# Multi-head attention scores by 32-partition row tiles, with the last half in two pieces, residuals opened behind the scores, and clock fillers tied to norm steps

### What does this kernel compute?

```python
x = ln(x + rotary_attention(x))                      # one head
x = ln(x + mha16(x, ctx, mask))                      # m0: 16 heads of 8
x = ln(x + (ffn0 := one_head_attention_then_8_expert_mixture(x)))   # relu, all 8 experts, inner 512
x = ln(x + mha16(x, x))                              # m1; |i-j| <= 64 never masks at length 64
x = ln(x + set_attention(x, ctx))                    # m2: below
x = ln(x + sparse_mixture(x))                        # silu gate, top 2 of 8 experts, inner 256

def mha16(q, kv):                                    # each of 16 heads, 8 wide
    s = (q @ Wq + bq) @ (kv @ Wk + bk).T / sqrt(8)
    return softmax(s) @ (kv @ Wv + bv) @ Wo + bo

def set_attention(Q, K):
    Qp = Q @ Wq + bq; Kp = K @ Wk + bk; Vp = Kp @ Wv + bv
    O = ln(Qp + softmax(Qp @ Kp.T / sqrt(8)) @ Vp) * g0 + b0      # per head
    O = ln(O + gelu(O @ Wo + bo)) * g1 + b1
    return O
```

### Which lines change?

- Queries go to one tile `qT` in one ScalarE instruction, for every attention and both tiles, and `qz` is gone. Scores of group g are a product over partitions 32g to 32g+31 alone. Groups 0 and 2 come first, then a wait for their end, then 1 and 3; VectorE waits for all four.
- In m1, the values are projected after the queries' wait and are placed by ScalarE instead of VectorE, and VectorE has only the keys before the scores.
- The second half of tile 1 (`in_quarters`) is shifted, exponentiated, transposed and copied in two pieces of 256 columns, the first copy by VectorE, the second by ScalarE. Tile 0's second half is copied by VectorE in all three attentions.
- The products that open the residual sum (bias and input) are issued after tile 1's scores instead of after tile 0's first transposes. Both of tile 0's halves are transposed together; tile 0's first attended half comes right after.
- Fillers: those of "q" are gone, "s" goes from 4 in bank x for tile 0 to 3 in bank c for tile 1, those of m0.o and m1.o are gone, m2.o goes from 6 to 8, "y" from 3+3 to 6+4. The 5 and 6 fillers that waited for m2.y and lb become ten pairs, each behind a step of the norms lb and l4.
- In m2 VectorE's extra turn is only in tile 1's list and ScalarE's extra turn in tile 0's is gone.
- `gate_scores` comes after the first up product of the second mixture instead of ahead of it.

The step lists of the semaphores, the constants and one memset follow and are left out here.

```diff
-CLOCK = {"start": (5, 0), "x0T": (1, 1), "v0": (2, 2), "o0": (1, 1), "v2ctx": (3, 3), "xT": (1, 1), "q": (1, 1), "m0.o": (0, 2),
-         "m1.o": (0, 2), "m2.o": (0, 6), "oT": (1, 1), "m0.w": (1, 5), "m1.w": (1, 5), "v1": (4, 1), "o1": (1, 1), "w1": (1, 1),
-         "zT": (1, 1), "m2.w": (0, 4), "x6T": (1, 1), "y": (3, 3), "s": (4, 0), "att0": (0, 0), "m2.y": (5, 0), "lb": (6, 0)}
+CLOCK = {"start": (5, 0), "x0T": (1, 1), "v0": (2, 2), "o0": (1, 1), "v2ctx": (3, 3), "xT": (1, 1), "m0.o": (0, 0),
+         "m1.o": (0, 0), "m2.o": (0, 8), "oT": (2, 0), "m2.oT": (2, 2), "m0.w": (1, 5), "m1.w": (1, 5), "v1": (4, 1), "o1": (1, 1), "w1": (1, 1),
+         "zT": (1, 1), "m2.w": (0, 4), "x6T": (1, 1), "y": (6, 4), "s": (0, 3)}
+NORMS = [(0, "lb.var"), (0, "lb.a"), (1, "lb.stats"), (1, "lb.var"), (1, "lb.a"), (0, "lb"), (1, "lb"), (0, "l4.var"), (0, "l4.ve"), (1, "l4.ve")]
+NORM_CLOCK = 2
...
+def in_quarters(i, hb):
+
+    return i == 1 and hb == 1
+
+
...
+                    project(at_bank("c", i), "m1k", xT[:, i]).then_inc(*pe_did[i].done("m1.k"))
                 if m == 2:
                     mm(at_bank("c", i), xT[:, i], weight("m2q"), start=True, stop=True).then_inc(*pe_did[i].done("m2.qt"))
-                keep_clock("q", i)
...
-                pe.wait_ge(*(act_did if q_by_scalar(m, i) else dve_did)[i].after(f"m{m}.q"))
+
+                def score(groups, step):
+
+                    for g in groups:
+                        rows = slice(32 * g, 32 * g + 32)
+                        for b in range(PAIR):
+                            at = slice(b * SEQ, (b + 1) * SEQ)
+                            last = mm(at_bank("ab"[g // 2], i, g % 2 * 256, 256)[at], qT[rows, i, at], kbd[m][rows, i, :, at],
+                                      start=m > 0, stop=m > 0 or g % 2 == 1, skip_group_check=m == 0)
+                    last.then_inc(*pe_did[i].done(f"m{m}.{step}"))
+
+                pe.wait_ge(*act_did[i].after(f"m{m}.q"))
+                if m == 1:
+                    values_of(at_bank("x", i, 3 * P), "m1v", xT[:, i]).then_inc(*pe_did[i].done("m1.v"))
                 pe.wait_ge(*(dve_did[i].after("m1.kbd") if m == 1 else pool_did[i].after(f"k{m}")))
-                for g in range(GROUPS):
-                    for b in range(PAIR):
-                        at = slice(b * SEQ, (b + 1) * SEQ)
-                        out = at_bank("ab"[g // 2], i, g % 2 * 256, 256)[at]
-                        last = mm(out, qz[:, i, g, at], kbd[m][:, i, :, at], start=m > 0, stop=m > 0 or g % 2 == 1, skip_group_check=m == 0)
-                    if g % 2:
-                        last.then_inc(*pe_did[i].done(f"m{m}.s{g // 2}"))
-                yield
+                score((0, 2), "sA")
+                pe.wait_ge(*pe_did[i].after(f"m{m}.sA"))
+                score((1, 3), "s")
+                if i:
+                    for j in range(TILES):
+                        if m == 1:
+                            pe.wait_ge(*act_did[j].after("m1.v"))
+                        with_bias(at_bank("x", j, 2 * P), f"m{m}o")
+                        if m < 2:
+                            mm(at_bank("x", j, 2 * P), xT[:, j], kc[:, K_ID:K_ID + P], start=False, stop=False)
+                    if m != 1:
+                        pe.wait_ge(*dve_did[i].after("m2.qt" if m else "v2ctx"))
+                    keep_clock("s", i, "c")
+                yield
+
                 def transposed(hb):
-                    pe.wait_ge(*act_did[i].after(f"m{m}.p{hb}"))
+
+                    pe.wait_ge(*act_did[i].after(f"m{m}.p{hb}a" if in_quarters(i, hb) else f"m{m}.p{hb}"))
                     for j in range(4):
-                        last = transpose(at_bank("ca"[hb], i, j * P), probs[:, i, hb, j * P:(j + 1) * P])
+                        if in_quarters(i, hb) and j == 2:
+                            pe.wait_ge(*act_did[i].after(f"m{m}.p1"))
+                        last = transpose(at_bank("c", 0, j * P) if in_quarters(i, hb) and j > 1 else at_bank("ca"[hb], i, j * P),
+                                         probs[:, i, hb, j * P:(j + 1) * P])
+                        if in_quarters(i, hb) and j == 1:
+                            last.then_inc(*pe_did[i].done(f"m{m}.pT1a"))
                     last.then_inc(*pe_did[i].done(f"m{m}.pT{hb}"))
 
                 def attend(hb):
-                    pe.wait_ge(*(dve_did if hb and not pt1_by_scalar(m, i) else act_did)[i].after(f"m{m}.pt{hb}"))
+                    if hb == 0:
+                        pe.wait_ge(*act_did[i].after(f"m{m}.pt0"))
+                    else:
+                        pe.wait_ge(*dve_did[i].after(f"m{m}.pt1a" if in_quarters(i, hb) else f"m{m}.pt1"))
                     for j in range(4):
+                        if in_quarters(i, hb) and j == 2:
+                            pe.wait_ge(*act_did[i].after(f"m{m}.pt1b"))
                         for b in range(PAIR):
                             last = mm(at_bank("b", i, (4 * hb + j) * 2 * VW, 2 * VW)[64 * b:64 * b + 64], pt[:, i, hb, j * P + b * SEQ:j * P + (b + 1) * SEQ],
                                       vpad[m][:, i, b, 4 * hb + j].rearrange("p u w -> p (u w)"), start=True, stop=True)
@@ -498,28 +518,18 @@
                         last.then_inc(*pe_did[i].done(f"m{m}.o"))
                         keep_clock(f"m{m}.o", i)
 
-
                 transposed(0)
+                transposed(1)
                 if i == 0:
-
-                    keep_clock("s", i, "x")
-                    for j in range(TILES):
-                        with_bias(at_bank("x", j, 2 * P), f"m{m}o")
-                        if m < 2:
-                            mm(at_bank("x", j, 2 * P), xT[:, j], kc[:, K_ID:K_ID + P], start=False, stop=False)
-                else:
-                    yield
-                transposed(1)
-                yield
-                attend(0)
-                keep_clock("att0", i, "c")
-                if i == 0:
-                    yield
+                    attend(0)
+                yield
+                if i:
+                    attend(0)
                 attend(1)
                 yield
                 pe.wait_ge(*dve_did[i].after("la" if m == 2 else f"m{m}.o"))
                 transpose(at_bank("c", i), zs[:, i] if m == 2 else os_[:, i].rearrange("p h d -> p (h d)")).then_inc(*pe_did[i].done(f"m{m}.oT"))
-                keep_clock("oT", i)
+                keep_clock("m2.oT" if m == 2 else "oT", i)
...
-                    for step in ("m2.y", "lb"):
-                        pe.wait_ge(*dve_did[i].after(step))
-                        keep_clock(step, i)
+                    for j, step in NORMS:
+                        pe.wait_ge(*dve_did[j].after(step))
+                        for _ in range(NORM_CLOCK):
+                            mm(banks["a"][0][:], idle[:, 0:P], idle[:], start=True, stop=True)
...
-                if f:
-                    lockstep(gate_scores)
                 for n in range(total + LAG):
+                    if f and n == 1:
+                        lockstep(gate_scores)
...
-                if q_by_scalar(m, i):
-                    act.wait_ge(*pe_did[i].after(f"m{m}.q"))
-                    act.wait_ge(rotated, 3)
-                    for g in range(GROUPS):
-                        at = slice(32 * g, 32 * g + 32)
-                        last = go(qz[at, i, g], at_bank("x", i, P)[at], ACT.Identity, bias=qcol[at, m:m + 1], scale=MHA_SCALE)
-                    last.then_inc(*act_did[i].done(f"m{m}.q"))
-                yield
+                act.wait_ge(*pe_did[i].after(f"m{m}.q"))
+                act.wait_ge(rotated, 3)
+                go(qT[:, i], at_bank("x", i, P), ACT.Identity, bias=qcol[:, m:m + 1], scale=MHA_SCALE).then_inc(*act_did[i].done(f"m{m}.q"))
+                yield
+                if m == 1:
+                    act.wait_ge(*pe_did[i].after("m1.v"))
+                    for u in range(2):
+                        at = slice(64 * u, 64 * u + 64)
+                        last = go(vpad[1][at, i, :, :, u, 0:HD], at_bank("x", i, 3 * P)[at].rearrange("p (b j d) -> p b j d", b=PAIR, d=HD), ACT.Copy)
+                    last.then_inc(*act_did[i].done("m1.v"))
+                    yield
 
                 def exp(hb):
                     if by_head(i, hb):
                         act.wait_ge(*dve_did[i].after(f"m{m}.mx{hb}"))
                         for h in range(HEADS // 2):
                             last = go(probs[:, i, hb, h * SEQ:(h + 1) * SEQ], scores(i, hb)[:, h], ACT.Exp, bias=mx[:, i, hb, h:h + 1])
+                    elif in_quarters(i, hb):
+                        act.wait_ge(*dve_did[i].after(f"m{m}.sc{hb}a"))
+                        go(probs[:, i, hb, 0:256], probs[:, i, hb, 0:256], ACT.Exp).then_inc(*act_did[i].done(f"m{m}.p{hb}a"))
+                        act.wait_ge(*dve_did[i].after(f"m{m}.sc{hb}"))
+                        last = go(probs[:, i, hb, 256:512], probs[:, i, hb, 256:512], ACT.Exp)
                     else:
```

(101 more changed lines are left out.)

### What does the profiler show before the change?

How to read it: one execution, slowest core, us unless ns; L and a number is a source line. 1 busy time by engine, 2 the same in 40 slices (tenths; PEclk the granted TensorE clock), 3 DMA queues, 4 the chain that set the end, 5 groups by cost and what they waited for, 6 DMA issues and landing times.

```text
span 136.3 us, 2992 instructions; the slowest of 8 cores (133.3 to 136.3 us)
## 1 busy us (share of the span) xinstructions
PE 120.6 (88%) x1087; PEld 88.1 (65%) x1087; DVE 82.3 (60%) x264; ACT 63.0 (46%) x179; POOL 50.3 (37%) x78
## 2 busy tenths in 40 slices
PE   6099998999998989999996999999997878999950
PEld 1067643678474768999993658756682327999940
DVE  0044696574562554465547596446938976969583
ACT  3012414772524567466642877255892514433300
POOL 8201680305999263344559990000003240000002
PEclk9999999999999999999999999999999999999998
DMA  3999999999999990000000000000000000000001
GB/s 61 205 281 305 319 255 269 292 231 163 156 170 274 339 332 29 0 5 0 0 0 0 5 0 0 5 0 5 5 0 0 0 0 0 5 0 0 5 2 39
DMA packets 3967, 12.80 MB, mean 94 GB/s; under 512 B 488, under 2 KB 1904, under 8 KB 3056
## 3 DMA queue, kind: packets, MB, share of 16 engines
q1 hardware_dynamic: 1744, 8.16, 19.0%
q0 software_dynamic: 1632, 2.62, 12.9%
q10 hardware_dynamic: 576, 1.81, 4.9%
HBM read 15.09 MB, written 0.13 MB: 112 GB/s over the span
## 4 chain that ended last, share of the span: by engine, by line
PE 66%; DVE 18%; DMA 4%; ACT 4%; POOL 3%; issue 3%; POOLq 0%; ACTq 0%
PE bank_x L628 8%; PE bank_a L380 5%; DMA head<-in_head 4%; PE bank_b L495 4%; PE bank_c L370 3%; PE bank_a L481 3%; PE bank_c L628 3%; POOL rstd L1162 3%; PE bank_a L370 3%; PE bank_b L481 3%; PE bank_b L373 2%; PE bank_b L374 2%; PE bank_b L375 2%; DVE stats L808 2%; PE bank_a L407 2%
## 5 line engine op out<-in xcount | busy, mean ns | idle before, releaser
L380 PE MATMUL bank_a<-idle 128*128 128x512 f16 x95 | 30.0, 399 | 1.2 <-DVE idle L1125 1.2
L1153 POOL TENSOR_TENSOR wmix<-wmix 128x512 f16<-128x512 f32 (+1 forms) x24 | 23.1, 998 | 11.2 <-DMA wmix<-in_wmix 11.2
L1162 POOL TENSOR_TENSOR rstd<-ve,half 128x1 f32<-128x1 f32 x8 | 4.6, 572 | 47.4 <-DVE ve L818 47.3
L1168 POOL TENSOR_TENSOR h<-h 128x256 f16<-128x256 f32 x16 | 10.9, 681 | 14.8 <-DVE h L996 14.7
L628 PE MATMUL bank_x<-wmix,h 128*128 128x128 f32 x96 | 14.7, 276 | 0.0
L380 PEld LDWEIGHTS bank_a<-idle 128*128 128x128 f16 x95 | 9.8, 110 | 7.2 <-DVE idle L1125 1.2
L996 DVE TENSOR_SCALAR h<-bank_a,head 128x256 f32<-128x256 f32 x16 | 7.7, 484 | 8.5 <-ACT h L770 8.5
L628 PEld LDWEIGHTS bank_x<-wmix,h 128*128 128x128 f32 x96 | 12.6, 192 | 0.2
L370 PE MATMUL bank_x<-head 128*128 128x128 f32 x12 | 4.1, 338 | 6.0 <-DMA head<-in_head 3.3
L770 ACT ACTIVATE h<-bank_a,head 128x256 f16<-128x256 f32 x16 | 7.6, 475 | 3.9 <-PE bank_a L375 3.9
L772 ACT ACTIVATE h<-bank_b,head 128x256 f32<-128x256 f32 x16 | 7.6, 475 | 3.8 <-PE bank_b L375 3.7
(11 more groups left out here) (218 smaller groups left out, 290.4 us busy)
## 6 DMA issues: line engine op xcount, KB each, us to landing
wmix<-in_wmix SPq DMA_DIRECT2D x7, 1024.0 KB, 14.3
wmix<-in_wmix POOLq DMA_DIRECT2D x4, 512.0 KB, 21.0
watt<-in_watt ACTq DMA_DIRECT2D x1, 900.0 KB, 17.1
watt<-in_watt ACTq DMA_DIRECT2D x1, 584.0 KB, 10.7
wmix<-in_wmix POOLq DMA_DIRECT2D x2, 256.0 KB, 20.3
head<-in_head SPq DMA_DIRECT2D x1, 287.5 KB, 6.0
watt<-in_watt ACTq DMA_DIRECT2D x1, 256.0 KB, 6.6
watt<-in_watt SPq DMA_DIRECT2D x1, 256.0 KB, 9.6
```

The source lines that it names most:

```text
L380: mm(banks[x][i][:], idle[:, 0:P], idle[:], start=True, stop=True)
L1153: g.tensor_tensor(wmix[:, 1, at], wmix32[:, at], wmix[:, 0, at], ALU.subtract).then_inc(*wmix_lo.done(n))
L1162: g.tensor_tensor(rstd[:, i], ve[:, i], half[:], ALU.pow).then_inc(*pool_did[i].done(name))
L1168: g.tensor_tensor(h16[:, n % HIDDEN, 1], h32[:, n % HIDDEN], h16[:, n % HIDDEN, 0], ALU.subtract).then_inc(*lo_done.done(c))
```

### What were the times without the change?

| | |
|---|---|
| median of 3 runs | 137.92 us |
| profiled execution | 138.16 us, span 136.3 us on its slowest core (133.3 to 136.3 us) |
| m0, 21.5 to 36.8 us | PE busy 15.20, VectorE 9.24, ScalarE 8.34, GpSimd 5.63 |
| m1, 72.2 to 90.8 us | PE busy 17.14, VectorE 12.67, ScalarE 10.96, GpSimd 9.78 |
| m2 and its norms, 90.8 to 112.0 us | PE busy 18.84, VectorE 15.21, ScalarE 11.51, GpSimd 3.48 |
| second mixture, 112.0 to 131.4 us | PE busy 18.82, VectorE 14.80, ScalarE 7.01 |

### Faster or slower?

Run time went down by 2.4%.

| | before | changed kernel |
|---|---|---|
| median, us | 137.98 (4 runs, 137.82 to 138.92) | 134.53 (4 runs, 134.14 to 134.87) |
| ratio | | 0.9758, 95% interval 0.9719 to 0.9797 |
| profiled execution, us | 138.16, span 136.3 | 134.87, span 133.1 |
| cores, us | 133.3 to 136.3 | 130.3 to 133.1 |

The forecast was 134.5 us. Ratios here leave out disturbed runs; medians count every run.

The account below looks back on a forecast made before the run. The 16-head attentions were taken as latency chains, not bound by one engine's throughput. Gains of 0.7 + 0.6 + 0.2 + 1.8 + 0.3 = 3.6 us, less about 0.2, took 3.4 off 137.92: 134.5 us, range 132.6 to 136.4.

Parts of the forecast that it names:

- the tails: End of each 16-head attention, behind the last exponential: 0.6 us off in each, 1.8 us in all.
- the heads: Before VectorE's first maximum in each 16-head attention: 0.2 us off in m0, 0.7 in m1, 0.6 in m2.
- the fillers of the norms: Last norm fillers, or doubled fillers of the output transpose, delay tile 1: about 0.2 us lost.
- the gate scores: Start of the second mixture, no longer behind scores that wait for a ScalarE copy until 113.05: 0.3 us off.
- the 4.95 us: VectorE's maxima and subtractions in m2, from 94.17 to the last exponential at 99.12: would stay unchanged.
- the one behind the last exponential: From the last exponential's start to PE's last attended products, 1.51 us in m2: 0.6 us off in each attention.
- VectorE would start 1.3 us after the first score product: Scores of each attention: first maximum about 1.3 us after the first score, including the added wait for groups 0 and 2.
- a falling clock: Sparser PE work drops the granted clock from 1.00, half-clock stretches double PE's share: about 139.0 us; chance of slower 0.09.
- The pieces: Tile 1's last half: last exponential of 0.63 us halved, one of two copies beside the other; within 0.6 us per attention.

### Why the prediction came out right

The measured time, 134.53 us against a forecast of 134.5, hides terms that missed in both directions. That they cancel to this degree is luck: the tails gave 1.16 us more than forecast, the heads 0.76 less, the fillers of the norms cost 0.43 more and the gate scores gave 0.13 less.

In what follows the head of an attention is the time before VectorE's first maximum of the scores, and its tail the time from there to the start of PE's last attended products (48 of them, probabilities times values).

**Main cause.** Most of the gain, 2.96 of 3.24 us in the traces, lies in the tails of the three 16-head attentions, and it comes from the new order on PE. Before, PE ran four fillers and the opening products of the residual between tile 0's first and second transposes, while the second probabilities were ready: in m0 their exponentials ended at 28.09 us and their transposes began at 29.88. Now the openings and three fillers run behind tile 1's scores, in a stretch where PE would wait for the exponentials. With the old order alone put back, and the clock held at 1.00 by seven fillers behind the scores, the tails of m0 and m2 took 6.90 and 6.46 us, as before the change (6.91 and 6.46), and the kernel 138.07 us, 0.9989 of the time before: the 3.45 us are gone, with the 32-partition score products and the pieces still in place. About 0.5 us of that loss is from the fillers of that run, which hold up m1.

The 32-partition products add to it: with them undone, the order kept, the kernel took 139.00 us. There the tails still kept 2.07 of their 2.96 us, and the loss was in the heads, which were even longer than before the change, as VectorE still waited for all the scores and ScalarE alone made the slower copies. So it isn't shown that the order gains nothing without the short products.

**Tails.** The forecast let the 4.95 us from the first maximum to the start of the last exponential stay, and took 0.6 us off behind that, in each attention, 1.8 in all. Measured were 1.31, 0.79 and 0.86 us in m0, m1 and m2, 2.96 in all. The mis-sized term was the one behind the last exponential: it fell by 1.11, 1.10 and 0.67 us (from 1.95, 2.03 and 1.51 to 0.84, 0.93 and 0.84). It was priced in m2 and carried to the others. In m2 only the biases are opened; m0 and m1 have the inputs' products too, and tile 0's second transposes started 2.25 and 2.24 us after the first there, against 1.81 in m2. Reading their own timelines would have shown it. The time up to the last exponential didn't quite stay: it went from 4.96, 4.87 and 4.95 to 4.76, 5.18 and 4.76 us. In m1 it grew because the fillers behind the scores are late for tile 0's transposes: without these three fillers m1's tail took 5.70 us instead of 6.11.

**Heads.** The forecast gave 0.2, 0.7 and 0.6 us for m0, m1 and m2; 0.74 in all came, as -0.06, 0.65 and 0.15. One step that failed was that VectorE would start 1.3 us after the first score product. It took 1.47 or 1.48 in all three attentions, where VectorE had started 1.08, 1.22 and 1.14 us after the first product before, on half of the scores. The other was how much earlier the first product would start. With 1.3 us, the forecast gains needed 0.42, 0.78 and 0.76 us; the product came 0.34, 0.90 and 0.49 us earlier, so m1's gain is right because the two misses cancel. In m1 VectorE lost the two value placements, and its first maximum now waits for PE; no run put the placements back alone. In m2 the tiles came further apart: tile 1's input transpose starts 0.71 us after tile 0's instead of 0.44, and tile 0's query product stands behind it on PE.

Side by side the products do run: those into the two banks start 0.01 us apart. The Trainium skill, "TensorE: Matmul & The Clock Gate", section "Part 3: Packing small matmuls — row/col tiling", describes such concurrent products on separate row groups, and by that the trace agrees. The time went into the wait between the two sets, 0.74 us from start to start. The Trainium skill's "TensorEngine Tiling (Array Packing)", "Gotcha 1: PSUM Pressure", says that different row tiles must not access one PSUM bank at the same time, which is a reason for that wait; no run here tried the short products without it.

**Fillers.** The forecast allowed 0.2 us for fillers that hold up tile 1. Tile 1's transpose for the second mixture lost 0.63 us, since the twenty norm fillers ran back to back until 108.6 us while the norm's output was ready at 107.62. With ten fillers the transpose followed the norm by 0.05 us at a clock of 1.00 and came 0.64 us earlier, but the kernel's time was not told apart: 0.9752 of the time before, against 0.9758. What the norm fillers do for the clock is seen on other cores than the slowest: before the change, cores 2, 3, 4 and 7 show a granted clock of 0.66 to 0.86 between 105 and 110 us, and with twenty or ten of these fillers all eight show 1.00. Those four cores (133.3 to 134.9 us) were not the longest ones, so no gain in time is shown for it.

**Gate scores.** The forecast was 0.3 us, on the reading that the gate scores wait for a ScalarE copy. The trace before shows them released at 113.05 by VectorE's `x`, which the up products need too, and the first up product 0.50 us later, at 113.55. With the gate scores moved, 0.56 us were won at the start of the second mixture. Inside it 0.39 were given back, where the gate products now take PE's time: 0.17 net. This is read from the two timelines; no run moved the gate scores alone.

**The clock.** The forecast named a falling clock as the way to a slower kernel, at 139.0 us. It is real, and it is averted by what the change puts behind the scores. With the openings put back between tile 0's transposes and nothing behind the scores, PE was idle for 1.12 us in m1, the granted clock fell to 0.50 and the kernel took 141.71 us, against 138.07 with seven fillers there. With the openings in their new place and the three fillers alone left out, the ratio to the kernel before was 0.9853 instead of 0.9758. The Trainium skill, "TensorE: Matmul & The Clock Gate", section "Part 1: The HAM clock gate", says that an idle TensorE drops to 1.2 GHz; the trace agrees, as 0.50 is that level.

**The pieces.** The forecast counted them inside the tails. With tile 1's last half whole, the kernel took 136.12 us, and the tails were 0.76 us longer in all.

### What carries over to other kernels?

Making an engine's work shorter pays only as far as the work behind it moves up: look for independent work that stands between two steps of a chain, and put it where the engine would wait anyway. When products on TensorE are made shorter, count the idle time they leave; see in the trace whether the granted clock falls behind it, and fill it if so. Here an unfilled slot cost about 1.3 us with the three fillers left out and 3.6 us with the openings moved back, against a gain of 3.45. Price each repetition of a stage from its own timeline, and read the account term by term even where the total comes out as forecast.

### What was not expected of the hardware?

The granted clock fell behind an idle stretch of PE of little more than a microsecond: 1.12 us in m1 with the openings moved back, 1.18 us in m2 with the three fillers left out. In the second case it stayed at 0.50 over the windows from 92 to 100 us, although PE counts as busy for all 2.00 us of each of them. Not every such gap does it: in m0 of the kernel with the openings moved back PE was idle for 1.75 us, from 26.15 to 27.90, and the clock stayed at 1.00. What spared m0 was not tried.
